# Reordering the initial loads of an attention and feed-forward kernel, with one semaphore per weight matrix

## The edit

The casts of x for chunks 0 and 1 are issued ahead of the weights. The weights are issued matrix by matrix (wk, wv, wq) and not interleaved; each has a semaphore of its own, and TensorE waits for wk before the first K, for wv before the first V and for wq before the first Q. The wait for the other 14 loads moves to the head of the second stage. The bytes moved are the same.

```diff
--- before.py
+++ after.py
@@ -82,6 +82,9 @@
 
         S = lambda name: E(nc.semaphore(name))
         sem_w = S("sem_w")
+        sem_wk1 = S("sem_wk1")
+        sem_wv1 = S("sem_wv1")
+        sem_wq1 = S("sem_wq1")
         sem_ms = S("sem_ms")
         gc = [S(f"gc{i}") for i in range(4)]
         str2 = [S(f"str{i}") for i in range(2)]
@@ -157,13 +160,23 @@
                 g.memset(shift_s[:, :], -SHIFT)
                 g.memset(eps_s[:, :], EPS)
                 g.drain().then_inc(sem_ms, 1)
+
+                def cast_early(tc):
+                    g.dma_start(out=xbf_a[tc * 512:(tc + 1) * 512, :],
+                                in_=x_seq_a[tc * 512:(tc + 1) * 512, :]).then_inc(gc[tc % 4], 16)
+                    g.dma_start(out=xobf_a[tc * 256:(tc + 1) * 256, :],
+                                in_=x_own_a[tc * 256:(tc + 1) * 256, :]).then_inc(gc[tc % 4], 16)
+                cast_early(0)
+                cast_early(1)
+                for ec in range(8):
+                    g.dma_start(out=wk_sb[:, ec * 1024:(ec + 1) * 1024],
+                                in_=wk_d.ap()[ec * 128:(ec + 1) * 128, :]).then_inc(sem_wk1, 16)
+                for ec in range(8):
+                    g.dma_start(out=wv_sb[:, ec * 1024:(ec + 1) * 1024],
+                                in_=wv_d.ap()[ec * 128:(ec + 1) * 128, :]).then_inc(sem_wv1, 16)
                 for ec in range(8):
                     g.dma_start(out=wq_sb[:, ec * 1024:(ec + 1) * 1024],
-                                in_=wq_d.ap()[ec * 128:(ec + 1) * 128, :]).then_inc(sem_w, 16)
-                    g.dma_start(out=wk_sb[:, ec * 1024:(ec + 1) * 1024],
-                                in_=wk_d.ap()[ec * 128:(ec + 1) * 128, :]).then_inc(sem_w, 16)
-                    g.dma_start(out=wv_sb[:, ec * 1024:(ec + 1) * 1024],
-                                in_=wv_d.ap()[ec * 128:(ec + 1) * 128, :]).then_inc(sem_w, 16)
+                                in_=wq_d.ap()[ec * 128:(ec + 1) * 128, :]).then_inc(sem_wq1, 16)
                 for dc in range(8):
                     g.dma_start(out=u1_sb[:, dc * 256:(dc + 1) * 256],
                                 in_=u1_d.ap()[dc * 128:(dc + 1) * 128, :]).then_inc(sem_w, 16)
@@ -174,13 +187,7 @@
                 g.dma_start(out=b2_sb[:, :], in_=b2_d.ap()[:, :]).then_inc(sem_w, 16)
                 g.dma_start(out=msk_sb[:, :], in_=msk_d.ap()[:, :]).then_inc(sem_w, 16)
                 g.dma_start(out=idf[:, :], in_=id_d.ap()[:, :]).then_inc(sem_w, 16)
-                def cast(tc):
-                    g.dma_start(out=xbf_a[tc * 512:(tc + 1) * 512, :],
-                                in_=x_seq_a[tc * 512:(tc + 1) * 512, :]).then_inc(gc[tc % 4], 16)
-                    g.dma_start(out=xobf_a[tc * 256:(tc + 1) * 256, :],
-                                in_=x_own_a[tc * 256:(tc + 1) * 256, :]).then_inc(gc[tc % 4], 16)
-                cast(0)
-                cast(1)
+                cast = cast_early
                 for tc in range(NCHUNK):
                     if tc + 2 < NCHUNK:
                         cast(tc + 2)
@@ -230,8 +237,8 @@
 
             @blk1.tensor
             def _(t):
-                t.wait_ge(sem_w, 16 * N0)
                 t.wait_ge(sem_ms, 1)
+                t.wait_ge(sem_wk1, 16 * 8)
                 for tc in range(NCHUNK):
                     xb = (tc % 2) * 4096
                     xob = (tc % 2) * 2048
@@ -247,6 +254,8 @@
                                           xt[:, xb + ec * 512:xb + (ec + 1) * 512],
                                           start=(ec == 0), stop=(ec == 7))
                         mm.then_inc(t_k, 1)
+                    if tc == 0:
+                        t.wait_ge(sem_wv1, 16 * 8)
                     for tt in range(4):
                         u = 4 * tc + tt
                         if u >= 2:
@@ -259,6 +268,8 @@
                                           wv_sb[:, ec * 1024 + 512:(ec + 1) * 1024],
                                           start=(ec == 0), stop=(ec == 7))
                         mm.then_inc(t_v, 1)
+                    if tc == 0:
+                        t.wait_ge(sem_wq1, 16 * 8)
                     t.wait_ge(str2[tc % 2], 128 * (tc // 2 + 1))
                     for dco in range(8):
                         u = 8 * tc + dco
@@ -447,6 +458,7 @@
             @blk2.tensor
             def _(t):
                 p1_dma_fence(t)
+                t.wait_ge(sem_w, 16 * 14)
                 for rc in range(2):
                     for dc in range(8):
                         mm = t.matmul(ps_s[rc][:, 0:1],
```

## What the kernel has to compute

```python
q = jnp.einsum('bse,ek->bsk', x, Wq)
k = jnp.einsum('bse,ek->bsk', x, Wk)
v = jnp.einsum('bse,ev->bsv', x, Wv)
scores = jnp.einsum('bqk,bsk->bqs', q, k)
...
attn = jax.nn.softmax(scores * Wq.shape[1] ** (-0.5), axis=-1)
out = jnp.einsum('bqs,bsv->bqv', attn, v)
return jnp.einsum('bqv,vo->bqo', out, Wo)
...
x = _layernorm(x + attn(x), axis=-1)
x = _layernorm(x + gelu(x @ U1 @ V1 + b1) @ U2 @ V2 + b2, axis=-1)
```

## The kernel as it stood

| what | us |
|---|---|
| time, median of 2 runs (2526.25 to 2542.32) | 2534.29 |
| time of the profiled execution | 2525.27 |
| its span on the slowest core | 2523.7 |
| PE busy over the span | 2138.1 (85%) |
| mean DMA rate over the span | 130 GB/s |
| start of PE's first matmul | 99.9 |
| issue of the first transposes | 71.1 |
| PE busy from 120 to 200 | 79.5 of 80 |
| PE busy from 300 to 600 | 297.2 of 300 |

### Profiler output for the unedited kernel

How to read it: one execution, slowest core, us unless ns; L and a number is a source line. 1 busy time by engine, 2 the same in 40 slices (tenths; PEclk the granted TensorE clock), 3 DMA queues, 4 the chain that set the end, 5 groups by cost and what they waited for, 6 DMA issues and landing times.

```text
span 2523.7 us, 43047 instructions; the slowest of 8 cores (2508.4 to 2523.7 us)
## 1 busy us (share of the span) xinstructions
PE 2138.1 (85%) x14088; PEld 1350.9 (54%) x14288; DVE 771.8 (31%) x1882; ACT 660.6 (26%) x1389; POOL 354.5 (14%) x653
## 2 busy tenths in 40 slices
PE   0399999999857888898898989898979899898995
PEld 0155455555435555555565656565656566565663
DVE  0143344444335434333314140404041311403104
ACT  0000000000023444334334342424243242423323
POOL 3000111111220010110110202030202112031120
PEclk9999999999878999899898989898989899998998
DMA  9767978786271121231341617171817346192570
GB/s 149 96 107 122 147 160 166 162 170 152 85 137 43 55 68 47 76 131 66 105 143 59 212 38 235 46 246 39 264 59 239 130 155 230 67 286 91 181 229 17
DMA packets 219886, 328.79 MB, mean 130 GB/s; under 512 B 122688, under 2 KB 127824, under 8 KB 218656
## 3 DMA queue, kind: packets, MB, share of 16 engines
q0 software_dynamic: 51120, 166.84, 27.0%
q1 hardware_dynamic: 168560, 159.18, 22.9%
HBM read 287.92 MB, written 77.07 MB: 145 GB/s over the span
## 4 chain that ended last, share of the span: by engine, by line
PE 54%; DVE 7%; issue 4%; ACT 3%; DVEq 3%; POOL 1%; ACTq 0%; POOLq 0%
PE ps_s L487 17%; PE ps_a L514 9%; PE ps_a L512 8%; PE ps_x L602 5%; PE ps_a L615 4%; PE ps_a L553 2%; PE ps_s L553 2%; PE ps_s L615 2%; DVE x1t L770 1%; DVEq L795 1%; PE ps_a L487 1%; PE ps_s L634 1%; PE ps_x L537 1%; PE ps_s L537 1%; DVE x L796 1%
## 5 line engine op out<-in xcount | busy, mean ns | idle before, releaser
L651 ACT ACTIVATE p_sb<-ps_s,shift_s 128x256 bf16<-128x256 f32 x512 | 241.7, 475 | 692.6 <-PE ps_s L487 692.4
L487 PE MATMUL ps_s<-qg,kst 128*128 128x256 bf16 x2808 | 363.3, 272 | 0.0
L392 POOL DMA_DIRECT2D vst<-vscr x351 | 188.7, 540 | 1117.6 <-PE ps_a L514 1032.3
L487 PEld LDWEIGHTS ps_s<-qg,kst 128*128 128x128 bf16 x2808 | 272.8, 97 | 108.1 <-issue 0.2
L245 PE MATMUL ps_s<-xt,wk_sb 128*128 128x512 bf16 x993 | 223.9, 383 | 105.2 <-DMA xt<-xbf 103.3
L514 PE MATMUL ps_a<-vst,p_sb 128*128 128x512 bf16 x702 | 264.7, 377 | 7.0
L738 DVE RECIPROCAL recip<-ps_x 128x1 f32<-128x1 f32 x32 | 3.7, 158 | 768.2 <-PE ps_a L514 768.0
L512 PE MATMUL ps_a<-vst,p_sb 128*128 128x512 bf16 x611 | 229.8, 376 | 0.0
L651 ACT ACT_TABLE_LOAD x30 | 38.5, 1283 | 698.0 <-PE ps_a L487 697.7
L245 PEld LDWEIGHTS ps_s<-xt,wk_sb 128*128 128x128 bf16 x1024 | 100.6, 98 | 224.7 <-issue 109.2
L615 PE MATMUL ps_a<-p_sb,v_sb 128*128 128x256 bf16 x704 | 145.4, 307 | 85.0 <-DVE p_sb L812 85.0
(11 more groups left out here) (109 smaller groups left out, 2646.9 us busy)
## 6 DMA issues: line engine op xcount, KB each, us to landing
vst<-vscr POOLq DMA_DIRECT2D x351, 256.0 KB, 4.8
kst<-kscr SPq DMA_DIRECT2D x351, 256.0 KB, 4.8
xbf<-x_seq POOLq DMA_DIRECT2D x16, 1024.0 KB, 14.1
xo<-x_own SPq DMA_DIRECT2D x32, 512.0 KB, 4.4
out<-outb SPq DMA_DIRECT2D x32, 512.0 KB, 3.2
kscr<-kstage POOLq DMA_DIRECT2D x51, 256.0 KB, 5.3
vscr<-vstage POOLq DMA_DIRECT2D x51, 256.0 KB, 3.4
xobf<-x_own POOLq DMA_DIRECT2D x16, 512.0 KB, 16.1
```

The costliest lines, as they stand in the source:

```text
L392: g.dma_start(out=vst[:, slot * 1024:(slot + 1) * 1024], in_=vscr_a[kb - R]).then_inc(vstS[slot], 16)
L487: mm = t.matmul(sbank(kb), k_tile(g_i, kb, dc), qg[:, qb + dc * 256:qb + (dc + 1) * 256], start=(dc == 0), stop=(dc == 7))
L651: sc.activation(p_sb[:, (it % 3) * 256:(it % 3 + 1) * 256], sbank(kb), AF.Exp, bias=shift_s[:, 0:1], scale=SCALE).then_inc(sem_exp, 1)
```

## Timing with the edit

The edit saved 0.73% of the run time.

The kernel took 2519.07 us (median of 17 runs) against 2529.52 us (median of 16) of the kernel before. The ratio is 0.9927, 95% interval 0.9906 to 0.9948: about 18 us faster.

What follows compares the result with a forecast made beforehand. Transposes of x bound the start, then PE the rest. K starting at about 84 instead of 106.8 gains 22 us; chunk 1 waits some 4 us, leaving 18 to 20, so 2515 us, range 2490 to 2534.

Steps and rivals of the forecast that it cites:

- What bounds the start: First 107 us: the transposes of x end last, not the weights; the eighth lands at 106.77, where K really starts.
- The turns, and the sum from them: Chunk 0: transposes pass one for one with weight packets, about 92 per us; K starts at about 84, 22 us gained.
- the transposes' own time: Chunk 0's eight transposes: their own time adds some 10 us to the turns taken with the weights.
- The size of a cast's packet: Loads' queue: a cast of x has packets of some 16 KB, a weight 1.8 KB, so transposes crawl beside casts.
- What is given back: Chunk 1: its transposes and those of xot meet chunk 2's cast until about 110; chunk 1 waits some 4 us.
- 18 to 20 us: Whole kernel: the gain left of 22 us after chunk 1 waits some 4 us for its transposes.
- That the lead stays to the end: After the start: once running, PE is the bound, so the gain of 18 to 20 us stays to the end.
- The other side: Transposes don't pass between weight packets, landing near 105 us; time stays at 2534 or rises to 2538; no separate chance given.

Runs made afterwards that it cites:

- the two with more holds: Changed kernel, weights held for chunk 0's transposes, plus constants and chunk 2's cast held for chunk 1's (0.9983), or every later cast held, constants in chunk 4 (0.9971).
- the run with all holds: Changed kernel, weights held for chunk 0's transposes, every later cast for those of the chunk ahead, constants in chunk 4; ratio 0.9971 to the kernel before.

## Review

### Why the prediction was right

The forecast was 2515 us from 2534.29, a ratio of 0.9924, within 2% and faster; measured were 0.9927 and 2519.07 us. In gains that is 19.3 us forecast and, by the ratio, 18.5 measured.

**The main cause.** The change gains only some 20 us, although it has the first weight matrix ready at 51 us, because K of the first chunk waits for eight transposing DMAs of x, and these take turns packet by packet with everything that GpSimd has put on its own queue. From 40 to 50 us the weights' queue moved 795 packets and the transposes' 794. K started in earnest at 83.2 us where it had been 106.8. With the weights held back until the transposes had landed, these passed in the 11 us from 32 to 43, 4608 packets, once the cast of x was off the queue, where beside the weights they had needed from 32 to 83; K then started at 62.9, when its weights had come. With the casts put back behind the weights and only the three semaphores kept, nothing was gained (ratio 0.9996, interval 0.9968 to 1.0024).

**What bounds the start.** The prediction said that the transposes of x end last, not the weights. Right: TensorE's one wait of 99.9 us in the kernel before was for `xt`, the last of the 38 loads had landed at 56.5, and separate semaphores alone changed nothing. With the order changed and the split undone, K started at 95.7 us in the mean of the cores, behind the last constant: of the 23.4 us by which K starts earlier, the order gives 11.0 and the split 12.4, and this only with the order.

**The turns, and the sum from them.** Predicted: about 4100 packets of transposes pass one for one with 3500 of the weights and some of the next load, and K starts at about 84. It took 92 packets per us and 10 us for the transposes' own time; measured were 4534 transpose packets from 32 to 83 us beside 4527 of the other queue, 89 per us with their own time in it, and K at 83.2. The Trainium skill states the rule in "DMA: Bandwidth & Descriptors", section "Queues, rings and completion order": each DMA engine goes round its queues, one packet from each. The trace agrees (795 against 794 packets, 801 against 800, 32 against 32). The same section gives 9 to 17 descriptors as typical of a packet; no run here shows how many there are in one.

**The size of a cast's packet.** The prediction took some 16 KB, dividing 0.56 MB by the casts' 34 packets in 80 to 85 us of the kernel before. That was off by two, since half of those packets are tiny. Of the 68 packets of both queues in that stretch 34 are the transposes', and 51 are under 512 B:

```profile
DMA packets 68, 0.57 MB, mean 113 GB/s; under 512 B 51, under 2 KB 51, under 8 KB 51
```

So 17 packets hold the 0.56 MB, 32 KB each. The sum didn't use the size, only that almost nothing passes beside a cast, so no term changed.

**What is given back.** The prediction let chunk 1 wait 4 us behind the cast of chunk 2. It didn't: its transposes were issued from 104.34 to 116.5, as that cast ended (it landed at 107.7), and K went on at 119.1 without a gap. This term of the sum stood for nothing: in the mean of the cores the lead was 23.4 us in chunk 0, 23.3 in chunks 1 and 2, and still 22.1 at the second stage. On the slowest core it did fall from 23.6 to 19.5, but from chunk 3 on and for other waits (1.8 us for chunk 2's transposes; in chunk 3 VectorE waited 8.1 us for a store of V to free its buffer, 4.5 before). That 18 to 20 us is what this core shows is therefore in part luck; the interval of the ratio, 13 to 24 us, doesn't tell 19 from 22.

**That the lead stays to the end.** It stayed: 19.5 us at the second stage and 20.0 at the end of the span on the slowest core, 22.1 and 22.3 in the mean of the cores. This is true of this change and no law: a lead of 48 us, made by letting every cast wait for the transposes ahead of it, began to go in chunk 4 and was 14.7 us at the second stage of the same core. It went mostly on waits behind the stores of V, which share the casts' queue: VectorE waited 59.1 us for them in the mean of the cores instead of 32.0, and TensorE 25.4 us for VectorE instead of 5.2. On two other cores a granted clock of 0.82 came on top. That kernel ended at a ratio of 0.9971. Three expectations built on holding loads back had the start of K in chunk 0 right to 9 us on every core. The totals were wrong: by 4 us where only the weights were held (ratio 0.9954, expected 0.992 to 0.994, within the noise), by some 25 to 40 us in the two with more holds (0.9983 and 0.9971, expected 0.982 to 0.987). They priced the first wait that a hold removes and not the next one that the early start makes.

**The other side.** The strongest rival had the transposes land only with the loads' queue empty, near 105 us. It is refuted by the 80 packets per us that passed beside the weights.

### What to carry to other kernels

Separate semaphores pay only once the order lets a part be ready early; here they moved the start of K by nothing with the old order and by 12 us with the new one. A queue that carries prefetches and stores both lets an early start hurt itself: the earlier the chunk ends, the sooner the next prefetch is put ahead of what someone is waiting for.

### What the runs showed of the hardware that was not expected

- A DRAM-to-DRAM cast in rows of 2 KB ran at 54 GB/s with no transposes beside it (20 to 25 us of its run) and at 91 GB/s later beside them (98 to 110 us), a cast in 32 KB packets at 105 GB/s (15 to 25 us of the changed kernel), so smaller packets are no free way to let another queue pass.
- A wait of TensorE cost more than its length. In the run with all holds TensorE of core 5 worked almost without a gap from 60 to 229 us, then stood still for 9.5 us, and the granted clock went from 1.00 (2.4 GHz) to 0.50 (1.2 GHz) in 235 to 240 us and was still 0.88 in the mean of the next ten.
- The recorded clock is not always the pace. The first 99 us of the kernel before, with TensorE idle, show 1.00, and so do the single matmuls 5 to 7 us apart from 56 to 81 us of the changed kernel and what follows them. Yet from 83.6 to 87.9 us the weight loads of K, one ahead of each matmul, are 0.43 us apart, and after that 0.21 (19 in 4.03 us): the recorded 1.00 covers both paces. The kernel before shows the same 0.43 us up to 111.3, so it costs both alike.
- In the run with all holds two cores of one die had 0.82 for 185 us of gapless work, while core 5 did the same work at 1.00, and so did the other two cores of that die (from 100 to 200 us). Nothing in the traces tells why those two.
